# Routed tiles in the order of their first unit, results added by pairs of units

## The chip, the cores and the metric

The kernel runs on one core of one Trainium2 chip. The metric is the device time of one execution in microseconds (us). The profile calls TensorE's matmuls PE and its weight loads PEld, VectorE DVE, ScalarE ACT, GpSimd POOL and SyncE SP; SPq and POOLq are the instructions of their sequencers, the DMA issues among them.

## What is computed

`x` has 16 x 128 tokens of 256 numbers, all float32. A convolution layer (short cross-attention by a Toeplitz product, with a skip term) is added to `x`; then a mixture of experts on the layer-normed result:

```python
scores = softmax(xt @ Wg.T)                       # 2048 tokens, 16 experts in 4 groups
topi = 4 best experts out of the 2 best groups
h = silu(einsum('td,eid->eti', xt, W1)) * einsum('td,eid->eti', xt, W3)   # INTER = 176
expert_out = einsum('eti,edi->etd', h, W2)
y = einsum('etd,te->td', expert_out, combine)     # combine: the score of a chosen expert
z = silu(xt @ Ws1.T) * (xt @ Ws3.T) @ Ws2.T       # shared expert, all tokens
x = x + (y + z)
```

Each token goes to four experts, so 8192 rows are routed.

## The kernel before

The tokens are cut into 16 units of 128 (`UNITS`). The program has three stages.

**Convolution (0 to about 137 us).** For each unit: layer norm, Toeplitz matmuls, sum, second layer norm; the router's logits and, in batches of four units, the four choices of each token, the rank of each choice within its expert and the scatter of the token's row (256 values, 16 weights, 16 destinations) to a region of `rows_scratch` in HBM that belongs to the expert (`scatter`, L599, GpSimd).

**Shared expert and map (to about 217 us).** `up_shared`, `silu_shared`, `hidden_shared`, `down_shared` and `add_z` compute z for all units and add it to `resid`. Between them VectorE works out the map of the routed tiles, in an order that is written out by hand (L1009 to L1052): `rows_per_expert` counts each expert's rows and tells SyncE where a padding block goes behind them (`pad_at`, L336); the other functions write, for each of 80 tile numbers, the expert (`tile_e`) and the first row (`tile_row`). An expert with n rows has n/128 tiles, rounded up. Tiles go by expert: all of expert 0, then expert 1. Numbers beyond the last filled tile point to a block of empty rows. `last_sends` adds to `tile_row` how many scatters of each of four buffers must have been sent before results may be read.

**Routed tiles (from about 217 us).** 79 tiles (`LIVE`) are run, the first 64 (`RINGED`) in a loop of four, the last 15 (`LAST`) unrolled. For a tile SyncE gathers 128 rows (L348; the last ones ahead of time, L353), TensorE transposes, multiplies by `w13` (L1213) and `w2` (L1270) of the tile's expert, ScalarE and VectorE do the activation, and GpSimd scatters the 128 result rows to `y_scratch` by an indirect DMA (L658). In the unrolled part the product of the activation moves to GpSimd (L667), and VectorE only picks weights and destinations (`take_last`, L1065) and writes two lists of destinations (L1079), one after the fourth and one after the fifteenth tile.

`y_scratch` has four slots a token, one for each chosen expert, in the order of the experts. After the gather of tile 64, SyncE reads slot k of all tokens as eight DMAs of 256 KB, once all tiles are sent that can write to slot k; VectorE adds each piece to `resid` (L1090); after the last slot SyncE stores `resid` by pairs of units (L377), and waits for all stores and all 79 scatters (L381):

```python
for k in range(TOPK):
    sends = [sp.value_load(tile_row[...]) for b in range(DEPTH)]      # L367
    for b in range(DEPTH):
        sp.wait_ge(y_sent[b], sends[b])                               # L371
    for i in range(PARTS):
        sp.dma_start(slot_parts[k][i], y_v[k, :, 2 * i:2 * i + 2, :]) # L374
```

An engine runs its instructions in the order written, so a wait holds everything behind it on that engine. SyncE issues all plain DMAs, GpSimd all indirect ones.

Of the kernel before, what the change touches and what calls it, by code (L numbers as in the profile page):

```python
# [63 lines left out]
SOON = 4  # L64


def build(nc, x_d, ctx_d, ctxt_d, ctxr_d, toep_d, bias_d, wg_d, w13_d, w2_d, ws13_d, ws2_d, out_d):
# [3 lines left out]
    with ExitStack() as ctx:  # L71
# [47 lines left out]
        io_j = sb("io_j", [1, E])  # L119
        io_t = sb("io_t", [1, TILES])  # L120
# [6 lines left out]
        tile_row = sb("tile_row", [1, TILES + TOPK * DEPTH], I32)  # L127
# [9 lines left out]
        wide_m = kv_flat[0:1, 2048:2048 + TILES * E].rearrange("p (t e) -> p t e", e=E)  # L137
        meta = kv_flat[0:1, 2048 + TILES * E:2048 + TILES * (E + 6)].rearrange("p (i t) -> p i t", i=6)
# [24 lines left out]
        def parts(*mems):  # L163
            return [mem[:, at:at + 2 * L].rearrange("p (u l) -> p u l", u=2)
                    for mem, n in mems for at in range(0, n * 2 * L, 2 * L)]

        slot_parts = [parts((wide_rep, PARTS)), parts((xn_tr_all[:].rearrange("p u b n -> p (u b n)"), PARTS)),
                      parts((kv_flat, PARTS)),
                      parts((prod[:].rearrange("p g h l -> p (g h l)"), 4), (ws13[:].rearrange("p b w n -> p (b w n)"), 2),
                            (ctx_n[:].rearrange("p q l -> p (q l)"), 1), (ctx_tr[:].rearrange("p q b n -> p (q b n)"), 1))]  # L170

# [6 lines left out]
        logit_ps = bank[7][:, 256:256 + E]  # L178
        rank_ps = [bank[i][:, at:at + NE].rearrange("p (t e) -> p t e", e=E) for i, at in
# [24 lines left out]
        counted, pad_ready = sem("counted"), sem("pad_ready")  # L204
# [12 lines left out]
        slot_in = [sem(f"slot_in{s}") for s in range(TOPK - 1)]  # L217
        part_in = [sem(f"part_in{i}") for i in range(PARTS)]
# [52 lines left out]
        C_IDENT, C_SUM, C_BLOCKS, C_ALL = 4, 5, 8, 21  # L271
# [3 lines left out]
        def _(sp):  # L275
# [269 lines left out]
        def _(pool):  # L545
# [57 lines left out]
            def routing_constants():  # L603
# [10 lines left out]
                done(nc.gpsimd.iota(io_j[:], [[P, E]], base=0, channel_multiplier=0, **exact))  # L614
                done(nc.gpsimd.iota(io_t[:], [[1, TILES]], base=0, channel_multiplier=0, **exact))
# [66 lines left out]
        def _(dve):  # L682
# [176 lines left out]
            cnt, tiles_e = meta[:, 0, 0:E], meta[:, 0, E:2 * E]  # L859
            upto = [meta[:, 1, 0:E], meta[:, 1, E:2 * E]]  # L860
# [505 lines left out]
```

## Time and profile before

| | |
|---|---|
| time, median of 3 (lowest to highest) | 426.32 us (425.06 to 426.63) |
| time of the profiled execution | 425.99 us |
| its span, first to last instruction | 424.2 us |
| mean granted TensorE clock | 0.987 of full speed |
| busy: PE, PEld, DVE, ACT, POOL | 94%, 70%, 55%, 42%, 47% of the span |
| DMA | 79.69 MB, 188 GB/s on average |

Busy shares are means over the three stages. Register, semaphore and DMA-issuing instructions of a sequencer are not counted as busy; a row of SPq in a timeline gives the issue of a DMA, not its transfer. Several instructions of one line that follow each other stand in one row, with their count behind the x.

### The profile page before, as it was taken

The page shows a single profiled execution, that of the slowest core. Times are in us where ns is not written, and L with a number is a line of the kernel's source. Part 1 is how long each engine was busy: PE and PEld are TensorE (multiplying, and loading weights), DVE is VectorE, ACT ScalarE, POOL GpSimd, SP SyncE. Part 2 cuts the span into 40 slices and gives each one's busy share as a digit, 9 for nine tenths or more (in the row PEclk, how much of TensorE's full clock was granted, in tenths as well). Part 3 has the DMA queues.
Part 4 walks back from the last instruction along what each step waited for, and adds up shares of the span by engine and source line. Part 5 has one row for each costly group of instructions (what it writes and reads, how often), then busy time and mean ns, then how long its engine had stood idle before and what let it go on. Part 6 is the DMA issues. An engine that isn't in the chain of part 4 may idle for free.

```text
span 424.2 us, 9273 instructions
## 1 busy us (share of the span) xinstructions
PE 399.4 (94%) x2157; PEld 296.0 (70%) x2158; DVE 234.4 (55%) x596; ACT 177.2 (42%) x543; POOL 198.2 (47%) x247
## 2 busy tenths in 40 slices
PE   7999999989999899679889999999999999999993
PEld 7888888877787455335567777777777777777772
DVE  3675779888786526409624444444444444443982
ACT  5357575646443530100113334434343434346662
POOL 3254323357786567556102344334433433346874
PEclk9999999999999999998999999999999999999998
DMA  7956645549769984244322443434344344378768
GB/s 262 357 189 186 227 149 209 202 155 296 284 243 364 298 311 170 105 155 167 111 71 86 129 128 123 128 123 132 119 128 133 122 126 137 121 244 264 251 207 301
DMA packets 45914, 79.69 MB, mean 188 GB/s; under 512 B 6144, under 2 KB 35168, under 8 KB 43840
## 3 DMA queue, kind: packets, MB, share of 16 engines
q1 hardware_dynamic: 39024, 59.57, 44.0%
q0 software_dynamic: 6864, 19.80, 12.0%
q8 instruction: 13, 0.21, 0.2%
q14 instruction: 13, 0.11, 0.1%
HBM read 54.95 MB, written 24.40 MB: 187 GB/s over the span
## 4 chain that ended last, share of the span: by engine, by line
PE 83%; another core or an unknown queue 5%; DVE 5%; issue 4%; POOLq 1%; ACT 1%; POOL 1%; DVEq 0%
PE heads L1213 21%; PE bank L1270 15%; PE heads L1121 12%; PE heads L1248 7%; PE heads L1123 6%; PE heads L1223 4%; PE bank L1236 4%; PE bank L1135 4%; PE bank L1260 3%; DVE kv L689 2%; PE bank L1146 2%; PE heads L1184 1%; PE bank L1162 1%; POOLq L666 1%
## 5 line engine op out<-in xcount | busy, mean ns | idle before, releaser
L658 POOL DMA_INDIRECT y_scratch<-toep,dest_i x64 | 61.7, 964 | 117.8 <-DVE dest_i L994 113.2
L1213 PE MATMUL heads<-w,toep 128*128 x316 | 106.7, 460 | 1.6 <-ACT toep L467 1.1
L1270 PE MATMUL bank<-w,toep 88*128 x316 | 81.3, 380 | 0.0
L1121 PE MATMUL heads<-toep,kv 128*128 128x256 f32 x256 | 77.9, 386 | 3.6 <-DVE kv L689 2.2
L599 POOL DMA_INDIRECT rows_scratch<-rows,slot_i x64 | 64.0, 1000 | 28.0 <-issue 20.8
L1213 PEld LDWEIGHTS heads<-w,toep 128*128 128x128 f32 x316 | 53.7, 190 | 19.0 <-issue 2.3
L473 ACT ACTIVATE toep<-heads 128x176 f32<-128x176 f32 x79 | 25.1, 318 | 78.0 <-PE heads L1213 78.0
L1270 PEld LDWEIGHTS bank<-w,toep 88*128 88x128 f32 x316 | 53.8, 190 | 4.7
L1123 PEld LDWEIGHTS heads<-toep,kv 128*128 128x128 f32 x256 | 48.6, 190 | 6.6
L718 DVE TENSOR_TENSOR prod<-heads,ctx_rep 128x1024 f32<-128x1024 f32 x32 | 39.0, 1220 | 23.2 <-PE bank L1135 20.8
L1248 PE MATMUL heads<-xn_tr_all,ws 128*128 128x512 f32 (+1 forms) x96 | 46.6, 629 | 3.5 <-DVE ctx_rep L972 3.2
L1123 PE MATMUL heads<-toep,kv 128*128 128x128 f32 x256 | 49.2, 274 | 0.0
L964 DVE COPY toep<-heads 88x256 f32<-88x256 f32 x64 | 26.9, 421 | 32.5 <-PE heads L1223 31.5
L479 ACT ACTIVATE toep<-bank 128x256 f32<-128x256 f32 x79 | 30.3, 384 | 34.0 <-issue 21.0
L1121 PEld LDWEIGHTS heads<-toep,kv 128*128 128x128 f32 x256 | 38.8, 192 | 4.5 <-issue 2.3
L957 DVE SCALAR_TENSOR_TENSOR toep<-toep,heads 128x176 f32<-128x176 f32 x64 | 25.4, 397 | 29.2 <-ACT toep L473 22.7
L1248 PEld LDWEIGHTS heads<-xn_tr_all,ws 128*128 128x128 f32 (+1 forms) x96 | 17.9, 193 | 24.8 <-issue 20.3
L689 DVE TENSOR_TENSOR kv<-bank,ctx_tr 128x2048 f32<-128x2048 f32 x15 | 34.2, 2283 | 0.3 <-issue 0.3
L467 ACT ACTIVATE toep<-bank 128x256 f32<-128x256 f32 x79 | 30.2, 383 | 8.2 <-PE bank L1236 8.2
L1223 PE MATMUL heads<-ident,toep 128*88 128x128 f32 x158 | 30.4, 272 | 0.7 <-POOL toep L667 0.7
L1236 PEld LDWEIGHTS bank<-ident,toep 128*128 128x128 f32 x130 | 18.3, 141 | 16.7 <-issue 9.9
L987 DVE COPY toep<-toep 128x2 f32 x64 | 11.6, 181 | 32.9 <-issue 22.0
(152 smaller groups left out, 488.8 us busy)
## 6 DMA issues: line engine op xcount, KB each, us to landing
ctx_rep<-ctxr_in SPq DMA_DIRECT2D x16, 1024.0 KB
toep<-rows_scratch SPq DMA_DIRECT2D x65, 144.0 KB
w<-w_in SPq DMA_DIRECT2D x16, 352.0 KB
w<-w_in SPq DMA_DIRECT2D x16, 176.0 KB
rows_scratch<-pad_row SPq DMA_DIRECT2D x17, 144.0 KB
ctx_tr<-ctxt_in SPq DMA_DIRECT2D x16, 128.0 KB
toep<-toep_in SPq DMA_DIRECT2D x4, 512.0 KB, 7.0
ctx_n<-ctx_in SPq DMA_DIRECT2D x16, 128.0 KB, 2.1
```

The costliest lines, as they stand in the source:

```text
L479: nc.scalar.activation(y_sb[b], dn_ps[p], ACT.Copy).then_inc(y_ready, 1)
L599: pool.indirect_dma_start(rows_d, bass.IndirectOffsetOnAxis(ap=slot_i[:, u, k:k + 1].bitcast(U32), axis=0), rows[:, u, :], None).then_inc( ...
L658: pool.indirect_dma_start(y_d, bass.IndirectOffsetOnAxis(ap=dest.bitcast(U32), axis=0), y_sb[b], None).then_inc(y_sent[b], 16)
L689: nc.vector.tensor_tensor(kv[:, u % 2, :, :].rearrange("p b (g i j) -> p (b g) i j", i=C, j=C), tr_ps.rearrange("p b (g i) -> p (b g) i", ...
L718: nc.vector.tensor_tensor(prod[:, par, :, :], y_ps[par], ctx_rep[:, u % 2, par::2, :], ALU.mult).then_inc(prod_ready, 1)
L1121: nc.tensor.matmul(y_ps[par][:, i, :], kv[:, q, 0, h * P:(h + 1) * P], toep[:, q * HH + h, :], start=True, stop=False)
L1123: last = nc.tensor.matmul(y_ps[par][:, i, P:], kv[:, q, 1, h * P:(h + 1) * P], toep[:, q * HH + h, 0:P], start=False, stop=True)
L1213: last = nc.tensor.matmul(up_ps[p], x_tr[p][:, blk, :], w13[:, bass.ds(e, 1), blk, :].rearrange("p a n -> p (a n)"), start=blk == 0, stop= ...
L1223: last = nc.tensor.transpose(ht_ps[p][:, c, :], hid[p][:, c * HI:(c + 1) * HI], ident[:])
L1236: last = nc.tensor.transpose(xt_ps[p][:, blk, :], src[:, blk * P:(blk + 1) * P], ident[:])
L1248: last = nc.tensor.matmul(bank[2 * (s % 2) + w][0:rows_c, :].rearrange("p (u n) -> p u n", u=GT), ws13[:, blk, w, c0:c0 + rows_c], xn_tr_a ...
L1270: last = nc.tensor.matmul(dn_ps[p], hid_tr[p][:, c, :], w2[:, bass.ds(e, 1), c, :].rearrange("p a n -> p (a n)"), start=c == 0, stop=c == 1)
```

## The change

The routed tiles go in the order of the unit in which their first row lies, experts mixed; within a unit by expert. A tile begins in unit u for expert e when the expert's count of rows passes a multiple of 128 there. When all tiles that begin in units 0 to u are sent, all results of these units are in `y_scratch`. So results are read by spans: seven pairs of units and two single units (`SPANS`). For a span SyncE loads four values, waits, and reads all four slots; VectorE sums them as (p0 + p1) + (p2 + p3) and adds them to `resid` (`add_up`); SyncE stores the span, two spans behind the reads (`AHEAD`). Two of the nine `add_up` stand among the `take_last`. Reads keep their place behind the gather of tile 64.

The new map is worked out on 128 partitions with 16 x 16 values each, by scans over units, and the two lists of 80 entries, one entry a partition, are turned to one row by two transposes on TensorE (`tile_lists`), placed behind `up_shared(10)`. `LIVE`, `RINGED` and the loop over tiles are unchanged.

```diff
--- before.py
+++ after.py
+SPANS = tuple((2 * i, 2) for i in range(PARTS - 1)) + ((UNITS - 2, 1), (UNITS - 1, 1))
+AHEAD = 2
+ROUND = float(3 << 22)
...
-        tile_row = sb("tile_row", [1, TILES + TOPK * DEPTH], I32)
+        tile_row = sb("tile_row", [1, TILES + len(SPANS) * DEPTH], I32)
...
-        slot_parts = [parts((wide_rep, PARTS)), parts((xn_tr_all[:].rearrange("p u b n -> p (u b n)"), PARTS)),
...
+        slot_parts = [[mem[:, u0 % 2:u0 % 2 + n, :] for mem in pair_parts[u0 // 2]] for u0, n in SPANS]
+        map_ps = [bank[7][0:1, at:at + TILES] for at in (288, 288 + TILES)]
...
@@ -362,21 +371,29 @@
-            for k in range(TOPK):
-
-                sends = [sp.value_load(tile_row[0:1, TILES + k * DEPTH + b:TILES + k * DEPTH + b + 1],
-                                       min_val=16 * (UNITS // DEPTH) * (k + 1), max_val=16 * (TILES // DEPTH))
-                         for b in range(DEPTH)]
+            def read_back(i):
+
+                u0, units = SPANS[i]
+                sends = [sp.value_load(tile_row[0:1, TILES + i * DEPTH + b:TILES + i * DEPTH + b + 1],
+                                       min_val=16, max_val=16 * (TILES // DEPTH)) for b in range(DEPTH)]
                 for b in range(DEPTH):
                     sp.wait_ge(y_sent[b], sends[b])
-                for i in range(PARTS):
-                    landed = part_in[i] if k == TOPK - 1 else slot_in[k]
-                    sp.dma_start(slot_parts[k][i], y_v[k, :, 2 * i:2 * i + 2, :]).then_inc(landed, 16)
-            for i in range(PARTS):
+                for k in range(TOPK):
+                    sp.dma_start(slot_parts[i][k], y_v[k, :, u0:u0 + units, :]).then_inc(part_in[i], 16)
+
+            def store(i):
+                u0, units = SPANS[i]
                 sp.wait_ge(finished, i + 1)
-                sp.dma_start(out_d[2 * i:2 * i + 2].rearrange("u p l -> p u l"), resid[:, 2 * i:2 * i + 2, :]
-                             ).then_inc(out_sent, 16)
-            sp.wait_ge(out_sent, 16 * PARTS)
+                sp.dma_start(out_d[u0:u0 + units].rearrange("u p l -> p u l"), resid[:, u0:u0 + units, :]).then_inc(out_sent, 16)
+
+            for i in range(len(SPANS)):
+                read_back(i)
+                if i >= AHEAD:
+                    store(i - AHEAD)
+            for i in range(len(SPANS) - AHEAD, len(SPANS)):
+                store(i)
+            sp.wait_ge(out_sent, 16 * len(SPANS))
             for b in range(DEPTH):
                 sp.wait_ge(y_sent[b], 16 * ((LIVE - 1 - b) // DEPTH + 1))
...
@@ -856,69 +871,76 @@
             def rows_per_expert():
                 dve.wait_ge(counted, 1)
-                then(nc.vector.tensor_reduce(cnt, count_ps[0:1].rearrange("p t e -> p e t"), AX_X, ALU.add))
-                nc.vector.tensor_tensor(pad_at[:], cnt, io_reg[0:1, :], ALU.add).then_inc(pad_ready, 1)
+                then(nc.vector.tensor_copy(cnt, count_ps.rearrange("p t e -> p e t")))
+                for at in range(0, E, TB):
+                    last = nc.vector.tensor_tensor_scan(upto[:, at:at + TB, :].rearrange("p e u -> p (e u)"), go_on[:],
+                                                        cnt[:, at:at + TB, :].rearrange("p e u -> p (e u)"), 0.0,
+                                                        ALU.mult, ALU.add)
+                then(last)
+                nc.vector.tensor_tensor(pad_at[:], upto[0:1, :, UNITS - 1], io_reg[0:1, :], ALU.add).then_inc(pad_ready, 1)
-            def tiles_per_expert():
...
+            def tile_starts():
+
+                then(nc.vector.tensor_scalar(full, upto, 1.0 / P, ROUND, ALU.mult, ALU.add))
+                then(nc.vector.tensor_scalar(full, full, ROUND, float(P), ALU.subtract, ALU.mult))
+                then(nc.vector.tensor_tensor(short, full, upto, ALU.is_lt))
+                then(nc.vector.scalar_tensor_tensor(first, short, float(P), full, ALU.mult, ALU.add))
+                then(nc.vector.scalar_tensor_tensor(full, first, float(-P), cnt, ALU.add, ALU.add))
+                then(nc.vector.tensor_tensor(starts, in_units(full), in_units(upto), ALU.is_ge))
+            def tile_places():
...
+            def tile_owners():
...
+                nc.vector.scalar_tensor_tensor(own[4], own[0], float(REGION), own[1], ALU.mult, ALU.add
+                                               ).then_inc(owners_ready, 1)
+            def last_sends():
...
+            def tile_map():
+
+                dve.wait_ge(map_done, 1)
+                then(nc.vector.tensor_copy(tile_e[:], map_ps[0]))
+                nc.vector.tensor_scalar(tile_row[:, 0:TILES], map_ps[1], float(E * REGION), None, ALU.add).then_inc(map_ready, 1)
...
@@ -1029,22 +1051,18 @@
             hidden_shared(7)
-            tiles_per_expert()
-            running_tiles()
-            tile_owner()
+            tile_starts()
             hidden_shared(8)
-            count_owner()
+            tile_places()
+            tile_owners()
             hidden_shared(9)
             add_z(8)
             add_z(9)
-            tiles_before()
-            count_before()
+            last_sends()
             hidden_shared(10)
             add_z(10)
             add_z(11)
-            first_rows()
-            last_sends()
-            tile_experts()
+            tile_map()
             hidden_shared(11)
...
@@ -1069,6 +1087,19 @@
+            def add_up(i):
+
+                u0, units = SPANS[i]
+                p0, p1, p2, p3 = slot_parts[i]
+                to = resid[:, u0:u0 + units, :]
+                dve.wait_ge(part_in[i], 16 * TOPK)
+                nc.vector.tensor_tensor(p0, p0, p1, ALU.add)
+                nc.vector.tensor_tensor(p2, p2, p3, ALU.add).then_inc(added, 1)
+                dve.wait_ge(added, 2 * i + 1)
+                nc.vector.tensor_tensor(p0, p0, p2, ALU.add).then_inc(added, 1)
+                dve.wait_ge(added, 2 * i + 2)
+                nc.vector.tensor_tensor(to, to, p0, ALU.add).then_inc(finished, 1)
...
             for j in range(LAST):
                 take_last(j)
...
-            for k in range(TOPK):
-                if k < TOPK - 1:
-                    dve.wait_ge(slot_in[k], 16 * PARTS)
...
+                if j + 1 == SOON:
+                    add_up(0)
+                elif j == (SOON + LAST) // 2:
+                    add_up(1)
+            for i in range(2, len(SPANS)):
+                add_up(i)
...
@@ -1236,6 +1261,14 @@
+            def tile_lists():
+
+                pe.wait_ge(owners_ready, 1)
+                pe.wait_ge(logits_ready, UNITS)
+                for i in range(2):
+                    last = nc.tensor.transpose(map_ps[i], tmp[0:TILES, 3 + i:4 + i], ident[0:TILES, 0:TILES])
+                last.then_inc(map_done, 1)
...
                 if s < GROUPS * len(CHUNKS):
                     up_shared(s)
+                if s == 10:
+                    tile_lists()
```

## Rows read from the trace of the kernel before

**Rows 1.** The page, its head.

```profile
span 424.2 us, 9273 instructions
...
```

**Rows 2.** Stretches: length, busy of PE, PEld, DVE, ACT, POOL; clock, DMA, GB/s.

```profile
...
396.00:410.00 14.00, 14.00 (x70) 10.51 (x69) 12.25 (x18) 9.20 (x29) 11.12 (x12) 1.00 0.74 243
...
```

**Rows 3.** Timeline, POOL at the end: start us, duration us, what.

```profile
...
396.09 1.28 POOL L658 DMA_INDIRECT y_scratch<-toep,dest_last  x1 [0.16 <-issue]
397.40 0.70 POOL L667 TENSOR_TENSOR toep<-toep,skip 128x176 f32<-128x176 f32 x1
...
419.36 0.96 POOL L658 DMA_INDIRECT y_scratch<-toep,dest_last  x1 [0.30 <-issue]
```

**Rows 4.** SyncE's waits: for whom, us in total, times, longest.

```profile
...
SPq L381 <- DMA y_scratch<-toep,dest_last: 5.2, 1, 5.2
SPq L371 <- DMA y_scratch<-toep,dest_i: 2.6, 1, 2.6
...
```

**Rows 5.** Timeline of SyncE's DMA issues at the end.

```profile
...
370.81 0.34 SPq L348 DMA_DIRECT2D toep<-rows_scratch  x1
373.59 4.08 SPq L374 DMA_DIRECT2D ctx_rep<-y_scratch  x8
383.33 4.56 SPq L374 DMA_DIRECT2D xn_tr_all<-y_scratch  x8
...
406.48 2.00 SPq L374 DMA_DIRECT2D prod<-y_scratch  x4
...
410.58 7.06 SPq L377 DMA_DIRECT2D out<-resid  x8
```

**Rows 6.** Lines L353 and L377: issue ns, lowest/median/highest.

```profile
...
L353 SPq DMA_DIRECT2D rows<-rows_scratch x14: 347/348/348, 239.1 to 368.3; - x14
...
L377 SPq DMA_DIRECT2D out<-resid x8: 372/657/1041, 410.6 to 416.8; - x8
...
```

**Rows 7.** Timeline of VectorE at the end.

```profile
...
381.55 0.17 DVE L1079 CAST dest_last<-picked_last 128x4 int32<-128x4 f32 x1
...
390.76 0.17 DVE L1079 CAST dest_last<-picked_last 128x11 int32<-128x11 f32 x1
390.85 5.64 DVE L1090 TENSOR_TENSOR resid<-resid,ctx_rep 128x512 f32<-128x512 f32 x8
...
```

**Rows 8.** Timeline of all engines ahead of the routed loop.

```profile
...
175.03 0.40 DVE L865 TENSOR_REDUCE kv<-bank 1x16 f32<-1x256 f32 x1
...
176.11 2.83 PE L1260 MATMUL bank<-ws,kv 128*128 128x256 f32 x12 [3.08 <-issue]
...
211.25 3.64 SPq L348 DMA_DIRECT2D toep<-rows_scratch  x4
211.92 0.42 DVE L978 TENSOR_TENSOR resid<-bank,resid 128x256 f32<-128x256 f32 x1 [1.66 <-PE bank L1260]
...
215.62 1.91 PE L1308 MATMUL bank<-ident 128*128 128x128 f32 x16
...
```

**Rows 9.** DMA issues, one row: count, KB each, median us to landing.

```profile
...
ctx_n<-ctx_in SPq DMA_DIRECT2D x16, 128.0 KB, 2.1
...
```

**Rows 10.** Tile prod in the last stretch: reads of y_scratch.

```profile
...
DMA to landing us min/median/max: 3.0/3.3/3.6
```

**Rows 11.** Line L837, ns.

```profile
...
L837 DVE TENSOR_TENSOR_SCAN route_tmp<-go_on,sel_bf x4: 284/284/284, 87.9 to 167.6; 128x64 f32<-128x64 f32 x4
...
```

**Rows 12.** Lines L367 and L336, the value loads, ns.

```profile
...
L367 SPq TENSOR_LOAD <-tile_row x16: 135/273/816, 371.2 to 399.9; - x16
...
L336 SPq TENSOR_LOAD <-pad_at x16: 3/528/684, 175.8 to 207.2; - x16
...
```

**Rows 13.** Chain of waits ahead of the routed loop: start, us, what.

```profile
...
162.63 9.91 another core or an unknown queue
...
179.41 8.21 another core or an unknown queue
...
191.60 5.26 PE heads L1248 x8
...
```

More of the change, by code:

```diff
@@ L216, in build @@
         y_sent = [sem(f"y_sent{b}") for b in range(DEPTH)]
-        slot_in = [sem(f"slot_in{s}") for s in range(TOPK - 1)]
-        part_in = [sem(f"part_in{i}") for i in range(PARTS)]
+        part_in = [sem(f"part_in{i}") for i in range(len(SPANS))]
         added, finished = sem("added"), sem("finished")
@@ L857, in slots @@
                                       ).then_inc(slots_ready, 1)
-            cnt, tiles_e = meta[:, 0, 0:E], meta[:, 0, E:2 * E]
-            upto = [meta[:, 1, 0:E], meta[:, 1, E:2 * E]]
+            cnt, upto, full, short, first = by_expert
+            starts, place_of, owns = by_unit
+            own = [tmp[:, i:i + 1] for i in range(5)]
+            need = tmp[0:1, 16:16 + len(SPANS)]
+            after, left = (tmp[0:1, at:at + len(SPANS) * DEPTH].rearrange("p (i b) -> p i b", b=DEPTH) for at in (32, 96))
@@ L862, in rows_per_expert, with in_units @@
+            def in_units(m):
+                return m.rearrange("p e u -> p u e")
             def rows_per_expert():
                 dve.wait_ge(counted, 1)
[L865 to L874 removed]
@@ L876, in running_tiles @@
-            def running_tiles():
-                for i, sh in enumerate((1, 2, 4, 8)):
-                    a, b = upto[i % 2], upto[1 - i % 2]
-                    then(nc.vector.tensor_copy(b[:, 0:sh], a[:, 0:sh]))
-                    then(nc.vector.tensor_tensor(b[:, sh:], a[:, sh:], a[:, 0:E - sh], ALU.add))
-            def tile_owner():
-                then(nc.vector.tensor_tensor(wide_m, io_t[:].unsqueeze(2).to_broadcast([1, TILES, E]),
-                                             upto[0].unsqueeze(1).to_broadcast([1, TILES, E]), ALU.is_ge))
@@ new lines, in tile_places @@
+            def tile_places():
+                then(nc.vector.tensor_tensor_scan(place_of.rearrange("p u e -> p (u e)"),
+                                                  go_on[:, 1:2].to_broadcast([P, UE]),
+                                                  starts.rearrange("p u e -> p (u e)"), -1.0 - TOK, ALU.mult, ALU.add))
+                then(nc.vector.scalar_tensor_tensor(owns, place_of, io_tok[:, 0:1], starts, ALU.is_equal, ALU.mult))
+            def tile_owners():
+                a, c = (m.rearrange("p e u -> p (e u)").rearrange("p (u e) -> p u e", e=E) for m in (full, short))
+                nc.vector.tensor_tensor(a, owns, io_e[:].unsqueeze(1).to_broadcast([P, UNITS, E]), ALU.mult)
+                then(nc.vector.scalar_tensor_tensor(c, in_units(first), -1.0 * (P + E * REGION), owns, ALU.add, ALU.mult))
+                nc.vector.tensor_reduce(own[0], a.rearrange("p u e -> p (u e)"), AX_X, ALU.add)
+                nc.vector.tensor_reduce(own[1], c.rearrange("p u e -> p (u e)"), AX_X, ALU.add)
+                then(nc.vector.scalar_tensor_tensor(own[2], io_tok[:, 0:1], -1.0, place_of[:, UNITS - 1, E - 1:E],
+                                                    ALU.add, ALU.subtract))
+                nc.vector.scalar_tensor_tensor(own[3], own[2], 0.0, own[0], ALU.max, ALU.add)
+                nc.vector.scalar_tensor_tensor(own[4], own[0], float(REGION), own[1], ALU.mult, ALU.add
+                                               ).then_inc(owners_ready, 1)
@@ new lines, in last_sends @@
+            def last_sends():
+                for (u0, units), at in zip(SPANS, range(len(SPANS))):
+                    last = nc.vector.tensor_copy(need[:, at:at + 1], place_of[0:1, u0 + units - 1, E - 1:E])
+                then(last)
+                then(nc.vector.tensor_tensor(after, need.unsqueeze(2).to_broadcast([1, len(SPANS), DEPTH]),
+                                             io_e[0:1, 0:DEPTH].unsqueeze(1).to_broadcast([1, len(SPANS), DEPTH]),
+                                             ALU.subtract))
+                then(nc.vector.tensor_scalar(after, after, float(TOK + DEPTH), None, ALU.add))
+                then(nc.vector.tensor_scalar(left, after, 1.0 / DEPTH, ROUND, ALU.mult, ALU.add))
+                then(nc.vector.tensor_scalar(left, left, ROUND, float(DEPTH), ALU.subtract, ALU.mult))
+                then(nc.vector.tensor_tensor(after, left, after, ALU.is_gt))
+                then(nc.vector.scalar_tensor_tensor(left, after, -1.0 * DEPTH, left, ALU.mult, ALU.add))
+                then(nc.vector.tensor_scalar(tile_row[:, TILES:].rearrange("p (i b) -> p i b", b=DEPTH), left, 16.0 / DEPTH, None,
+                                             ALU.mult))
```

69 lines of the change are left out of this document (16 added, 53 removed).

## The prediction

> **What bounds the kernel now.** I read the last microseconds first, since the change rebuilds them. The profiled execution has a span of 424.2 us [rows 1] inside a time of 425.99 us; the median of the runs shown is 426.32. The sum below is made against 425.99 (1.8 us lie outside the span), and the 0.3 us to the median is noise here. The table of stretches shows TensorE busy for 14.00 of 14.00 us from 396 to 410, with the tiles in full flow [rows 2]: the 79 tiles follow each other at TensorE's pace. The change does not touch that work. Mixing experts only changes which slice of `w13` and `w2` a matmul reads, a slice that is already picked by a register for every tile, so I cost the new order of tiles itself at nothing.
>
> What ends the program? Seven of the 79 tiles hold no rows: running the reference's router on its drawn inputs gives 72 filled tiles. GpSimd still scatters all 79, the last at 419.36 [rows 3]. The queue's waits end with 5.2 us at L381 for that scatter [rows 4], so it is known to have landed at about 422.9 (the last store is issued until 410.58 + 7.06 = 417.64 [rows 5], plus 5.2), and 1.3 us later the span closes. The final read-back starts at 406.48 and the stores at 410.58 [rows 5]: both are over before 422.9. **So the read-back, add and store are already hidden behind seven empty tiles.** Making them earlier cannot shorten the span; making them late can lengthen it.
>
> **The tail of the change.** The new schedule helps only if SyncE gets to it. By the same router the tiles begun by the end of units 0 to 15 number 16, 16, 16, 23, 32, 32, 34, 39, 46, 48, 49, 56, 62, 64, 66, 72. So the first spans are complete early, but the reads stand in SyncE's program behind the gather of tile 64, which ends at 370.81 + 0.34 = 371.15 [rows 5], as before. From there SyncE now has, in one order, nine groups of four value loads, four reads each (36 reads where there were 32) and nine stores.
>
> Prices. *Value loads:* the first group runs from 371.15 to the first read at 373.59 without a wait, 2.44 us; the second from 373.59 + 4.08 = 377.67 to 383.33, less the 2.6 us wait, 3.0 us [rows 4, 5]. I take 2.44 for the first and 2.7 for the others. *Reads:* eight issues of 256 KB in 4.08, so 2.04 for four [rows 5]. For the two single-unit spans a 128-row DMA issues in 0.35 [rows 6]; with gaps 1.6 for four. *Stores:* 0.37 to 1.04, median 0.66 when back to back [rows 6]; spread out I take 0.55. *Adds:* eight adds of 512 columns take 5.64 [rows 7], 0.70 each; four with two waits on themselves 2.85. With 256 columns one costs 0.42 [rows 8], four about 1.75. *Landing of a read:* 2.1 for 128 KB alone [rows 9], at least 3.0 for 256 KB in this stretch [rows 10]; for the last of four half-size reads I take 2.8. *Landing of a store of 128 KB:* no row; the nearest is the last scatter of the same size, 422.9 - 419.36 = 3.5, of which 0.96 is GpSimd's own work [rows 3], so 2.6 after an issue of 0.35. The bounds are 2.1 and 3.5.
>
> VectorE's side: its fourth take and the first list end at 381.55 + 0.17 = 381.72, its eleven later ones and the second list at 390.93 [rows 7]. `add_up(0)` goes in at 381.72 (its data, issued by 375.6, has landed) and ends at 384.6; six more takes (six elevenths of 9.21, 5.0 us) and `add_up(1)` end at 392.4; the last five, the list and `add_up(2)` at 381.72 + 9.21 + 3 x 2.85 = 399.5.
>
> SyncE's side, all us: reads 0, 1, 2 issued by 375.6, 380.4, 385.1; store 0 by 385.7; reads 3 by 390.4; store 1 waits for `add_up(1)`, 393.0; reads 4 by 397.8; store 2 waits for `add_up(2)`, 400.1. From here nothing it meets is unfinished, and **SyncE itself is the chain**: reads 5 by 404.8, store 3 405.4, reads 6 410.1, store 4 410.7, reads 7 (half size) 415.0, store 5 415.5, reads 8 419.8. The 72nd tile, which reads 8 wait for, was already in by 406.48 before [rows 5], so that wait is free. Stores 6 and 7 go out while the last reads land: 419.45 + 2.8 = 422.25. `add_up(8)` ends at 424.0, its store lands at 424.0 + 0.35 + 2.6 = 426.95, and with the same 1.3 the span would be 428.25, that is **+4.1 us**.
>
> A side effect: the second list of destinations on VectorE now comes at 390.93 + 5.70 = 396.6, and GpSimd's scatter of tile 68, which started at 396.09 [rows 3], needs it. GpSimd is held by about 0.5 us; what queues behind it is its multiply for tile 71, which ran at 397.40 and ended at 398.10 [rows 3], and then TensorE's turn of that tile. Its period has idle time to give that back, and even a lost microsecond on TensorE stays under the later SyncE chain. Price nothing; without that slack at most 1 us, on a chain that no longer ends last.
>
> **The map.** In `rows_per_expert` a reduction of 0.40 gives way to a copy of 128 x 256 (0.42, as the 256-column read of PSUM) and four scans of 64 at 0.284 [rows 8, 11]; the small add behind it stays. That is +1.15, ahead of the `add_z(2)` that TensorE's matmul at 176.11 [rows 8] waits for. If all of it reaches TensorE it is 1.15; if the stall that follows swallows it, 0. I take 0.5. The two tiny transposes of `tile_lists` are new on TensorE: 16 transposes took 1.91 [rows 8], so 0.25 for two. The new map itself is shorter on VectorE than the old one, which had four operations of 1280 elements, but the chain of waits from 191.6 on runs through TensorE's own matmuls (5.26 us of them at once [rows 13]), and VectorE's map stands beside them, so I count no gain. The gathers start at 211.25, and TensorE wants the first tile when its warm-up transposes end, 215.62 + 1.91 = 217.5 [rows 8]; with 2 to 3 us for a landing [rows 9, 10] the pad writes, which start 1.15 later, stay hidden. Sum of the front: +0.75, bounds 0 and +1.4.
>
> Total: +4.1 + 0.75 = +4.8, so 425.99 + 4.8 = **430.8 us**, slower by 1.1%.
>
> **A rule against the trace.** The loads of `tile_row` took 135/273/816 ns (lowest, median, highest), those of `pad_at` in the pad loop 528 in the median [rows 12]. The Trainium skill (DMA: Bandwidth & Descriptors, Latency and other measured facts) puts a floor of about 600 ns under a tensor_load. By that page the 16 loads of the last four groups would cost about 5 us more than here, an estimate, and the time would be about 436. The trace does not agree for this line, where the median is under half of it, but the pad loop comes near.
>
> **Rivals.** *Dear loads:* if the loads cost what they did in the pad loop, 0.255 more each, the 16 on the chain add 4.1: 434.9. For it: each group stands behind a store and four reads, and the highest loads reach 816 [rows 12]. Against it: the median of the same line.
>
> *Hidden anyway (same):* SyncE at its cheapest (groups 2.44, reads 2.04 and 1.5, stores 0.37, both landings 2.1) ends reads 8 at 417.9 and the span at 425.0; without a cost in the front that is 426.8, within 0.5%. For it: every price has a row that low. Against it: all must be low together. The change then gives nothing, because the empty tiles end the program as before.
>
> *Faster:* the other side needs the front. The chain of waits holds 9.9 us before ScalarE's L487 at 172.5 and 8.2 us before VectorE's L978 at 187.6, "another core or an unknown queue" [rows 13]. VectorE's program just ahead of the second changes. If a stall of this kind fell away where the order shifts, 8.2 less in the front against +4.8: 422.6. It decides from 6.6 us saved. Against it: nothing in the change removes a transfer from that stretch.
>
> **How the numbers follow.** Forecast 0.56, dear loads 0.12, hidden anyway 0.22, faster 0.10. About 0.5%, 2.1 us, is what a measurement can tell from no change: slower begins at 428.5, faster below 424.2. So slower 0.68, same 0.22, faster 0.10. The forecast's own range, from high prices (groups 3.0, stores 0.66, landings 3.0 and 3.5, front +1.3), goes to about 434. The range given reaches over the hidden case and close to the dear loads, and leaves out faster and about half of the dear loads: 426.0 to 434.5.
>
> **What would show it.** Right: in the new trace the last store is issued after 423, the queue's last wait is for a store and not for a scatter; SyncE's reads come in nine groups about 5 us apart with no long wait after store 2; the routed loop keeps its pace; VectorE waits for reads between the last adds. Wrong: if the last wait is still the scatter's at about 423 (hidden), if groups are 6 us apart (dear loads), or if TensorE's warm-up transposes, at 215.6 before, come more than 2 us earlier or later (the front).

## The result and the profile after

| | kernel before | changed kernel |
|---|---|---|
| median of its runs, first measurement | 425.76 us | 431.99 us |
| ratio with 95% interval, first measurement | | 1.0103 [1.0052, 1.0154] |
| ratio with 95% interval, second measurement | | 1.0088 [1.0061, 1.0115] |
| profiled execution, its span | 425.99, 424.2 us | 428.49, 426.7 us |

The medians take in every execution, while the ratios leave out those in a slower state (four of the changed kernel's ten here), so they are not the quotients of the medians. The change costs about 1%, 3.7 to 4.4 us.

Where the time went is read with one measure: the **tail**, from the end of SyncE's gather of tile 64 (the last issue before the reads) to the end of the span. Before it was 424.2 - 371.15 = 53.1 us [rows 1, 5]. The timeline of SyncE's DMA issues in the changed kernel (start, duration, line, count) gives 426.7 - 369.53 = 57.2, **+4.1 us**:

```profile
369.19 0.34 SPq L357 DMA_DIRECT2D toep<-rows_scratch  x1
...
387.46 1.89 SPq L383 DMA_DIRECT2D xn_tr_all<-y_scratch  x4
390.45 0.38 SPq L388 DMA_DIRECT2D out<-resid  x1
393.79 1.90 SPq L383 DMA_DIRECT2D xn_tr_all<-y_scratch  x4
397.88 0.38 SPq L388 DMA_DIRECT2D out<-resid  x1
401.27 2.58 SPq L383 DMA_DIRECT2D kv<-y_scratch  x4
...
407.66 2.09 SPq L383 DMA_DIRECT2D kv<-y_scratch  x4
...
413.66 1.76 SPq L383 DMA_DIRECT2D prod<-y_scratch  x4
...
419.02 1.49 SPq L383 DMA_DIRECT2D prod<-y_scratch  x4
420.56 4.42 SPq L388 DMA_DIRECT2D out<-resid  x3
```

The reads (L383), which were over when the first store went out at 410.58 before [rows 5], now end at 420.51, and the issue of the last store ends at 424.98. Ahead of stores 1 and 2 there are gaps of 1.1 us (389.35 to 390.45) and 2.2 us (395.69 to 397.88): these stores wait for `add_up`, as VectorE's timeline below shows. GpSimd's last scatter comes as long after the gather of tile 64 as before: 417.54 - 369.53 = 48.0 against 48.2 [rows 3, 5]. TensorE's pace is untouched; what ends the program is new. SyncE's waits (for whom, us in total, times, longest) say it:

```profile
SPq L388 <- DVE resid L1101: 3.1, 1, 3.1
...
SPq L74 <- DMA out<-resid: 1.2, 1, 1.2
```

The 3.1 us are the last store's wait for the last `add_up`; the list does not hold the gaps ahead of stores 1 and 2. The 5.2 us for the scatter [rows 4] are gone. The last wait is for a store (L74 is the helper that closes the program). The chain of waits, cut to 405 to 427 us, is SyncE's own work: its value loads (L378) and its read issues (L383) hold half of that stretch, and only then come the last landing and VectorE.

```profile
by line: SPq L378 32.4%; SPq L383 19.1%; DMA prod<-y_scratch 12.9%; issue 12.7%; SPq L388 4.1%; DVE prod L1099 2.0%; DVE prod L1096 1.9%; DVE resid L1101 1.9%; DVE prod L1097 1.6%; SPq L381 0.6%
...
405.01 1.04 SPq L378
...
420.08 2.83 DMA prod<-y_scratch
...
424.19 0.43 DVE resid L1101
```

VectorE's timeline shows both halves. `add_up(2)` ends at 397.85 and store 2 starts at 397.88, so up to there SyncE follows VectorE; afterwards VectorE idles for reads (in brackets the idle time ahead and what ended it):

```profile
394.44 0.17 DVE L1110 CAST dest_last<-picked_last 128x11 int32<-128x11 f32 x1
394.53 0.68 DVE L1096 TENSOR_TENSOR ctx_rep<-ctx_rep 128x512 f32<-128x512 f32 x1
...
396.57 1.28 DVE L1101 TENSOR_TENSOR resid<-resid,ctx_rep 128x512 f32<-128x512 f32 x1
...
407.92 0.69 DVE L1096 TENSOR_TENSOR kv<-kv 128x512 f32<-128x512 f32 x1 [3.21 <-DMA kv<-y_scratch]
...
414.20 0.74 DVE L1096 TENSOR_TENSOR kv<-kv 128x512 f32<-128x512 f32 x1 [3.17 <-DMA kv<-y_scratch]
...
422.94 0.43 DVE L1096 TENSOR_TENSOR prod<-prod 128x256 f32<-128x256 f32 x1 [3.12 <-DMA prod<-y_scratch]
```

### The profile page after: what moved, and what is told of

Its sections match the earlier page's. It is cut to its first block, busy times and chain, and to the rows that moved or that the text cites. A ratio compares the mean times of both kernels' runs of the same rounds, so it can differ in the third digit from the quotient of the medians.

```text
span 426.7 us, 9357 instructions
## 1 busy us (share of the span) xinstructions
PE 399.5 (94%) x2159; PEld 297.0 (70%) x2160; DVE 233.6 (55%) x612; ACT 177.2 (42%) x543; POOL 195.7 (46%) x245
## 4 chain that ended last, share of the span: by engine, by line
PE 72%; SPq 10%; issue 5%; DVE 5%; DMA 3%; ACT 2%; another core or an unknown queue 2%; POOL 0%; DVEq 0%; POOLq 0%; ACTq 0%
PE heads L1238 17%; PE bank L1303 12%; PE heads L1146 12%; PE heads L1281 7%; PE bank L1293 6%; PE heads L1148 6%; SPq L378 4%; SPq L383 4%; PE bank L1160 4%; PE bank L1261 3%; PE heads L1248 3%; DMA toep<-toep_in 2%; PE bank L1171 2%; DVE kv L704 2%
## 5 line engine op out<-in xcount | busy, mean ns | idle before, releaser
L616 POOL DMA_INDIRECT rows_scratch<-rows,slot_i x64 | 62.7, 980 | 30.3 <-issue 19.3
L1148 PEld LDWEIGHTS heads<-toep,kv 128*128 128x128 f32 x256 | 48.6, 190 | 6.6
L1281 PE MATMUL heads<-xn_tr_all,ws 128*128 128x512 f32 (+1 forms) x96 | 43.4, 596 | 0.0
L1146 PEld LDWEIGHTS heads<-toep,kv 128*128 128x128 f32 x256 | 38.8, 192 | 4.3 <-DVE kv L704 2.2
L1281 PEld LDWEIGHTS heads<-xn_tr_all,ws 128*128 128x128 f32 (+1 forms) x96 | 17.2, 184 | 19.3 <-issue 18.8
```

The costliest lines, as they stand in the source:

```text
L616: pool.indirect_dma_start(rows_d, bass.IndirectOffsetOnAxis(ap=slot_i[:, u, k:k + 1].bitcast(U32), axis=0), rows[:, u, :], None).then_inc( ...
L1146: nc.tensor.matmul(y_ps[par][:, i, :], kv[:, q, 0, h * P:(h + 1) * P], toep[:, q * HH + h, :], start=True, stop=False)
L1148: last = nc.tensor.matmul(y_ps[par][:, i, P:], kv[:, q, 1, h * P:(h + 1) * P], toep[:, q * HH + h, 0:P], start=False, stop=True)
L1281: last = nc.tensor.matmul(bank[2 * (s % 2) + w][0:rows_c, :].rearrange("p (u n) -> p u n", u=GT), ws13[:, blk, w, c0:c0 + rows_c], xn_tr_a ...
```

## The experiments

Ratios are against the kernel before on the same chip. In the table, the columns behind the tail are us after the gather of tile 64: the end of the last read's issue, and the starts of the last store's issue and of the last scatter.

| kernel | ratio | tail | reads out | last store issued | last scatter |
|---|---|---|---|---|---|
| before | | 53.1 | 39.4 | 45.7 | 48.2 |
| before, again | | 52.6 | 38.8 | 44.8 | 48.2 |
| changed | 1.0103 [1.0052, 1.0154] | 57.2 | 51.0 | 55.1 | 48.0 |
| changed, again | 1.0088 [1.0061, 1.0115] | 56.3 | 49.6 | 54.2 | 48.3 |
| ahead8 | 0.9957 [0.9925, 0.9989] | 52.0 | 41.4 | 47.0 | 47.9 |
| ahead3 | 1.0020 [0.9979, 1.0062] | 53.2 | 46.7 | 51.1 | 48.6 |
| one_load | 0.9971 [0.9945, 0.9998] | 52.5 | 42.4 | 48.1 | 48.8 |
| unit_read | 1.0005 [0.9973, 1.0036] | 54.1 | 46.5 | 52.0 | 48.4 |
| all3 | 0.9976 [0.9949, 1.0003] | 52.6 | 36.0 | 44.4 | 48.9 |
| before_72 | 0.9896 [0.9869, 0.9922] | 50.0 | 38.9 | 44.8 | 31.0 |
| after_72 | 0.9941 [0.9909, 0.9972] | 52.5 | 46.8 | 50.4 | 30.9 |
| all3_72 | 0.9766 [0.9709, 0.9822] | 44.9 | 35.2 | 40.9 | 32.4 |
| before_scans | 1.0070 [1.0039, 1.0101] | 52.9 | 38.9 | 45.4 | 48.8 |
| map_late | 1.0104 [1.0065, 1.0144] | 56.9 | 50.5 | 54.8 | 48.7 |

**Stores out of the way of the reads.**

```diff
-AHEAD = 2
+AHEAD = 8
```

> All reads of the changed kernel go out before any store; nothing else moves. Tails are counted from the end of the gather of tile 64, which is free of the front: 53.05 us before, 57.15 after. SyncE as the chain: with no store and no wait for VectorE between the reads they are all issued about 44 us after that gather, the last store is issued by about 50, and the last scatter ends the program again: a tail of 52 to 53.5, so 4 to 5 us less than the changed kernel, level with the one before. Rival, the transfers are the limit (reads of 1 MB a span at some 200 GB/s): the reads land later instead, and the tail stays at 56 to 57.

Measured: tail 52.0, ratio 0.9957. All stores go out behind the last read, and SyncE again waits for the scatter:

```profile
403.97 6.04 SPq L383 DMA_DIRECT2D prod<-y_scratch  x8
410.05 6.40 SPq L388 DMA_DIRECT2D out<-resid  x9
```

```profile
SPq L398 <- DMA y_scratch<-toep,dest_last: 2.8, 1, 2.8
```

The nine groups of loads and the 36 reads are all still there, and yet the reads are out 9.6 us earlier. Of these the gaps ahead of stores 1 and 2 are 3.3, and the issues of the six stores ahead of the last read 2.6. The same 36 value loads are cheaper too, 9.7 us in sum against 13.2. So the loads and reads alone do not make the tail; the stores between them do, with their waits, which hold all later reads, and their own issues. The rival, transfers as the limit, expected a tail of 56 to 57.

**One step of that.** The same constant at 3 lets one more span of reads pass.

```diff
-AHEAD = 2
+AHEAD = 3
```

> The stores stand three spans behind the reads instead of two. In the changed kernel SyncE was held 1.1 us at store 1 and 2.1 us at store 2 for VectorE's adds, 3.2 us in all, and reads 8 were issued 51.0 us after the gather of tile 64. Theory A (the wait for VectorE and SyncE's own issue work both count): the 3.2 us and one store of 0.6 leave the path of the reads, so reads 8 are out by about 47.2 us after that gather and the tail is 53 to 54.5 us, ratio to the kernel before 1.000 to 1.004. Rival B (only the issue work counts, the waits are made up for elsewhere): reads 8 at about 50.4, tail about 56.6, ratio about 1.009. Rival C (the waits alone make the tail long): the scatter ends the program, tail 52 to 52.5, ratio about 0.996.

Measured: reads out at 46.7 and tail 53.2, as theory A had it (47.2; 53 to 54.5). Its profiled execution lost 3.6 us among the first routed tiles in a stretch of lower granted clock (0.53 in the mean from 217 to 228 us); the tail, counted from later, is not touched by that. The list of SyncE's waits shows both ends close together:

```profile
SPq L388 <- DVE resid L1101: 2.8, 1, 2.8
SPq L74 <- DMA out<-resid: 0.9, 1, 0.9
SPq L398 <- DMA y_scratch<-toep,dest_last: 0.3, 1, 0.3
```

After the last add it still meets a scatter that has not landed (0.3 us). One place in the order of one queue carries most of the loss.

**Less issue work.** The four buffers' counts are replaced by one, to which all four are waited for (a little later than needed):

```diff
-                sends = [sp.value_load(tile_row[... + b ...]) for b in range(DEPTH)]
+                sends = [sp.value_load(tile_row[0:1, TILES + i * DEPTH:TILES + i * DEPTH + 1], ...)] * DEPTH
```

> One value load a span where there were four: all four buffers wait for the same count, that of the first buffer, which is the highest. SyncE as the chain: three loads with their register work cost 1.7 to 2 us a span, so the four groups behind store 2 give back 7 us, more than the 4 us by which the tail is too long; the scatter ends the program again, tail 52 to 54. Rival, the loads run beside something else that is waited for (landing, adds): tail 56 to 57.

Measured: tail 52.5, ratio 0.9971. Three loads less in each group shorten the distance between the stores behind store 2 from about 5.9 us to between 3.1 and 4.1, and SyncE's listed waits for VectorE grow from 3.1 to 8.0 us:

```profile
396.45 0.38 SPq L388 DMA_DIRECT2D out<-resid  x1
397.55 1.94 SPq L383 DMA_DIRECT2D kv<-y_scratch  x4
399.53 0.48 SPq L388 DMA_DIRECT2D out<-resid  x1
400.74 2.84 SPq L383 DMA_DIRECT2D kv<-y_scratch  x4
403.62 0.49 SPq L388 DMA_DIRECT2D out<-resid  x1
```

```profile
SPq L388 <- DVE resid L1101: 8.0, 4, 3.9
```

Behind store 2 the chain is therefore SyncE's issue work, and shortening it ends the loss as well. Next, fewer reads of the same bytes: one DMA a unit brings all four slots (span 0 keeps its four reads; the count that VectorE waits for follows).

```diff
-                for k in range(TOPK):
-                    sp.dma_start(slot_parts[i][k], y_v[k, :, u0:u0 + units, :]).then_inc(part_in[i], 16)
+                for u in range(u0, u0 + units):     # spans 1 to 8
+                    sp.dma_start(mem[:, :, u % 2, :], y_v[:, :, u, :].rearrange("k p l -> p k l")).then_inc(part_in[i], 16)
```

> Spans 1 to 8 are read by one DMA a unit that takes all four slots (512 rows of 1 KB) where there were four a span: 20 read issues in place of 36, the same rows and bytes. If an issue costs by the DMA (0.47 each), the chain behind store 2 loses 2 x 0.9 and 2 x 1.4 us: tail about 53. If it costs by the row, 128 rows 0.35 and 256 rows 0.47 say 0.24 + 0.0009 a row, so 512 rows 0.7: a pair 1.4 in place of 1.9, a single 0.7 in place of 1.6, together 2.8 less: tail about 54.5. If issue does not count: 57.

Measured: tail 54.1, between the two expectations and nearer to the one by rows. The rows of the issues decide otherwise: a read of 512 rows takes 0.36 to 0.44 us in the median, about what one of 256 takes in the changed kernel (0.47), so the issue goes by the DMA.

```profile
L388 SPq DMA_DIRECT2D xn_tr_all<-y_scratch x4: 359/434/512, 386.0 to 394.3; - x4
...
L388 SPq DMA_DIRECT2D prod<-y_scratch x2: 360/364/368, 411.0 to 415.2; - x2
```

From store 2 (397.88 here too) to the last read it is then 17.7 us instead of 22.6. The tail falls by 3.1 and not by all of these 4.9: the larger reads of the last two spans take 4.1 us to land, where those of 128 KB in the changed kernel took 2.0 to 2.8, and store 2 goes out 0.5 us later after the gather of tile 64 (28.8 against 28.35).

```profile
DMA to landing us min/median/max: 4.1/4.1/4.1
```

**All three edits together.**

> The three edits together (all reads ahead of the stores, one load a span, one read a unit). If the empty tiles hide everything behind them, it is no faster than the first two alone: tail 52 to 53.5, level with the kernel before. If the tail of the kernel before still had exposed reading in it, below 51.

Measured: tail 52.6, and the reads are out at 36.0, earlier than in any other kernel of 79 tiles, for nothing: SyncE then waits 6.6 us for the last scatter. With 79 tiles about 52 us is the floor that the empty tiles set.

```profile
SPq L404 <- DMA y_scratch<-toep,dest_last: 6.6, 1, 6.6
```

**The empty tiles taken away.** To show what the new order is worth when nothing hides it, `LIVE` is set to 72 (the map for other inputs can need 79, so these three kernels fit these inputs alone). The rows of all 79 tiles are still gathered.

```diff
-LIVE = TILES - 1
+LIVE = 72
```

> The kernel before with 72 tiles, without the seven empty ones (right for these inputs alone). The read of the last slot waits for the 72nd tile as before, so if the empty tiles only covered it, the tail shrinks little: reads from 406.5, stores until 417.6, landing and close about 421, a tail of about 50, 3 us less than 53.05. If the tiles set the end by themselves: seven times 2.49, a tail of 36.

> The changed kernel with 72 tiles. SyncE as the chain: the tiles were not what ended it, so the tail stays at 56 to 57, 6 to 7 us longer than that of the kernel before with 72 tiles. Rival, contention with the empty tiles' scatters makes the changed tail long: it falls by several us.

> The changed kernel with the three edits and 72 tiles. The 72nd tile's result lands about 35 us after the gather of tile 64; behind it stand one load, a read of one unit, four small adds and a store of 128 KB: about 9 us. Tail 44 to 46, 4 to 6 us less than the kernel before with 72 tiles, 7 to 9 less than with 79. If VectorE's 36 adds or the transfers pile up instead: 48 or more.

Measured: before_72 has a tail of 50.0, only 3.1 us shorter though its last scatter comes 17.2 us earlier: now the read-back by slots is exposed, and SyncE's last wait is 4.2 us for a store.

```profile
SPq L72 <- DMA out<-resid: 4.2, 1, 4.2
```

For after_72 a tail of 56 to 57 was expected, and 52.5 came: **a miss**. With eight unrolled tiles instead of 15 VectorE has seven takes less before `add_up(2)`, which ends at 390.57, before SyncE gets to store 2 at all. Stores 1 and 2 no longer wait, and store 2 goes out 24.8 us after the gather of tile 64 instead of 28.3. From store 2 to the last store it is 25.6 us, against 26.8 and 25.7 in the two profiles of the changed kernel, so the rival, contention with the empty tiles' scatters, explains at most 1.2 us. The expectation had left out that VectorE holds stores 1 and 2 in the changed kernel. all3_72 meets its expectation: 44.9, ratio 0.9766. So the order by units does allow an earlier end, 5 us earlier than before_72 (whose ratio is 0.9896), once its read-back is cheap and nothing follows it.

**The front.** Two of these runs are the kernels before and after once more, unaltered:

> The kernel before, profiled once more, as a second sample of its front. If the front is the same each time, the warm-up transposes ahead of the routed loop start at 215.6 again, and the changed kernel's 213.8 is the change; if the stalls there move from execution to execution, it differs by a microsecond or more.

> The changed kernel unaltered, once more, for its front. Theory A (scans passed on in full, as ten scans in the kernel before showed, and no gain from the shorter map): tail +4.4 and front +0.9, ratio about 1.0125. Rival B (the shorter map gives back about what the scans cost): ratio 1.009 to 1.0105. In either case the tail is 57 us, and the start of the warm-up transposes may differ by a few us from the 213.7 of the first profile, as it did between two executions of the kernel before (215.6 and 211.9).

The other two load VectorE with scans whose result is unused, one where the change adds its scans, one where the old map's last three functions stood:

```diff
             def rows_per_expert():          # before_scans, in the kernel before
+                for _ in range(10):
+                    then(nc.vector.tensor_tensor_scan(flat(8), go_on[:], go_on[:], 0.0, ALU.mult, ALU.add))
                 dve.wait_ge(counted, 1)
...
             def tile_map():                 # map_late, in the changed kernel
+                for _ in range(8):
+                    then(nc.vector.tensor_tensor_scan(flat(8), go_on[:], go_on[:], 0.0, ALU.mult, ALU.add))
                 dve.wait_ge(map_done, 1)
```

> The kernel before with ten more scans of 64 columns (result unused) ahead of its count of rows per expert, each waiting for the one before it: about 10 x 0.32 = 3.2 us of VectorE ahead of add_z(2), some three times what the change adds there. Theory of the forecast (0.5 of 1.15 us reaches the end): +1.4 us, ratio about 1.0033. Rival 1 (all of it reaches the end): +3.2 us, ratio about 1.0075. Rival 2 (a stall that follows swallows it, as the changed kernels' fronts, which were no longer than before, suggest): ratio 0.999 to 1.001.

> The changed kernel with eight more scans of 64 columns (result unused) at the place where tile_map stands between add_z(11) and hidden_shared(11): about 8 x 0.32 = 2.6 us of VectorE, close to what the old map's three functions took at that place. Theory A (the old map stood on the path there, and the new one gives these microseconds back): the warm-up transposes come about 2.6 us later in relation to the shared expert, tail unchanged at about 57 us, ratio to the kernel before about 1.016. Rival B (VectorE has slack there, and the forecast was right to count no gain): ratio as the changed kernel had it, 1.010.

Measured: before_scans 1.0070, that is 3.0 us (1.7 to 4.3 by the interval) for 3.21 us of scans. Rival 2 is out, half of the scans' time lies just outside the interval, and rival 1, that all of it reaches the end, fits best. The changed kernel's copy and four scans are the same kind of delay, and their rows in VectorE's timeline are 0.42 and 0.84 us:

```profile
174.36 0.42 DVE L886 COPY kv<-bank 128x256 f32<-128x256 f32 x1
174.81 0.84 DVE L888 TENSOR_TENSOR_SCAN kv<-go_on,kv 128x64 f32<-128x64 f32 x4
175.69 0.17 DVE L892 TENSOR_TENSOR pad_at<-kv,io_reg 1x16 int32<-1x16 f32 x1
175.78 0.73 DVE L1000 TENSOR_TENSOR resid<-bank,resid 128x256 f32<-128x256 f32 x2
```

From the first of them to `add_z(2)` it is 1.42 us where it was 0.53 [rows 8 for the start, 175.56 for the end], so +0.89, and by before_scans all or most of it should reach the end. The second measurement of the changed kernel, 1.0088, has 3.7 us in all, and its tail is 3.2 to 3.7 us longer than the two of the kernel before: next to nothing is left for the front, though the interval is 1.1 us to either side. So something may give the 0.9 us back. The profiles show where the first routed tile starts, as seen from the end of `pad_at`, which has the same place in VectorE's order in every kernel (all times us after it, except the first column):

| kernel | `pad_at` ends at | gather of tile 0 issued | warm-up transposes end | first tile on TensorE |
|---|---|---|---|---|
| before | 175.63 | 35.6 | 41.9 | 41.7 |
| before, again | 174.19 | 35.4 | 39.6 | 39.4 |
| before_72 | 174.71 | 36.7 | 41.9 | 41.7 |
| changed | 175.85 | 37.6 | 39.8 | 39.8 |
| changed, again | 176.29 | 38.1 | 38.7 | 40.3 |
| one_load | 174.91 | 36.4 | 39.7 | 39.5 |
| unit_read | 176.72 | 36.4 | 38.7 | 38.6 |
| all3 | 175.52 | 36.6 | 38.6 | 38.7 |
| map_late | 177.21 | 37.8 | 42.7 | 42.5 |

Two chains end here. TensorE's runs through the shared expert to the warm-up transposes (38.6 to 39.8 in the changed kernels without added scans, 39.6 to 41.9 before). Three things lengthen it, and not the same ones in every execution:

```profile
191.60 5.26 PE L1248 MATMUL heads<-xn_tr_all,ws 128*128 128x512 f32 x8 [3.19 <-DVE ctx_rep L972]
...
209.58 0.68 DVE L972 TENSOR_TENSOR kv<-prod,heads 96x512 f32<-96x512 f32 x1 [0.58 <-ACT prod L487]
...
210.32 5.46 PE L1260 MATMUL bank<-ws,kv 128*128 128x256 f32 x24 [1.40 <-DVE kv L972]
```

These lines are of the first profile of the kernel before. The first thing is the wait of 3.19 us for VectorE in the first line, ahead of the old map's functions; before_72 has it too (3.03 us), while before_again, before_scans and all ten profiles with the new map lack it. What holds VectorE there the trace does not say ("another core or an unknown queue" [rows 13]), and whether the change removes it is not shown.

The second thing is the granted clock, at 0.5 of full speed (1.2 GHz) for a stretch of every front: behind the wait above, eight matmuls took 5.26 us where 3.60 is usual.

The third is the old map. In the first profile it cost nothing, since `hidden_shared(11)` stands behind it and waits 0.58 us for ScalarE, the second line above. In the second profile `hidden_shared(11)` follows about 3 us of operations on one partition without a gap, and TensorE waits 2.42 us for it where it waited 1.40, so 1.0 us more (1.2 in before_scans):

```profile
202.79 0.22 DVE L899 TENSOR_TENSOR kv<-io_t,kv 1x80 f32<-1x80 f32 x1
...
205.69 0.23 DVE L921 TENSOR_TENSOR tile_e<-kv 1x80 int32<-1x80 f32 x1
205.85 0.67 DVE L972 TENSOR_TENSOR kv<-prod,heads 96x512 f32<-96x512 f32 x1
```

In the changed kernel it is two operations, and `hidden_shared(11)` waits for ScalarE:

```profile
206.09 0.22 DVE L942 CAST tile_e<-bank 1x80 int32<-1x80 f32 x1
206.34 0.23 DVE L943 TENSOR_SCALAR tile_row<-bank 1x80 int32<-1x80 f32 x1
207.70 0.68 DVE L994 TENSOR_TENSOR kv<-prod,heads 96x512 f32<-96x512 f32 x1 [1.13 <-ACT prod L504]
```

So VectorE has slack there, and the 2.56 us of scans of map_late reach TensorE by only 1.3 us (a wait of 2.66 instead of 1.40). Its 42.7 has another 1.5 us from the 24 matmuls behind that wait, which took 6.95 us instead of 5.46 with the granted clock at 0.5 from 210.9 to 214.3:

```profile
211.22 6.95 PE L1295 MATMUL bank<-ws,kv 128*128 128x256 f32 x24 [2.66 <-DVE kv L996]
```

The other chain is SyncE's: 16 padding blocks, then the gathers. Where about 2.2 us are needed from the gather's issue to the first tile, the kernel before has 6.1, 4.0 and 5.0, so 1.8 to 3.9 to spare. In the changed kernels this chain has become the bound, or nearly: in seven of the ten the first tile starts 2.1 to 2.2 us behind the gather. In the second profile of the changed kernel TensorE stands still for it:

```profile
213.12 1.91 PE L1343 MATMUL bank<-ident 128*128 128x128 f32 x16
216.56 0.44 PE L1261 MATMUL bank<-ident,toep 128*128 128x128 f32 x2 [1.52 <-DMA toep<-rows_scratch]
```

So in the traces TensorE's chain is shorter with the new map, by the old map's 1.0 to 1.2 us or by the unexplained wait of about 3 us, and the padding chain, which starts 0.9 us later, cuts this gain off. The times do not show a gain: map_late, whose first tile comes 2.2 to 2.7 us later behind `pad_at` than in the changed kernel's two profiles, measured 1.0104 against 1.0103 and 1.0088. Its theory A (1.016) lies outside the interval, and rival B (1.010) fits. The intervals are 0.3 to 0.5% to either side, and its profiled execution was 2.3 us above the median of its runs. How much arrives on average stays open, between nothing and about 1.5 us.

## Why the prediction was right, and where it was not

Forecast 430.8 us, 1.1% slower; measured 1.0103 and 1.0088, inside the range.

- **What ends the program.** Borne out: the empty tiles hid the old read-back, and the new one is long enough to come out from under them. The last wait is for a store, the last store is issued after 423, VectorE waits for reads between the last adds, and the routed loop keeps its pace. The hidden rival falls with the last wait; ahead8, one_load and all3 are what it would have looked like. The faster rival falls by the time. Of its two unexplained waits [rows 13], the 9.9 us near 162 are there again, with 9.8, in the second profile of the changed kernel; the 8.2 us before VectorE's L978 are in none of the changed kernels' profiles, but the second profile of the kernel before lacks them too.
- **VectorE lets store 2 go.** Forecast 399.5 - 371.15 = 28.35 us after the gather of tile 64, measured 397.88 - 369.53 = 28.35 (28.5 in the second profile).
- **SyncE's chain behind it: mis-sized.** From there to the last read it was to be 20.3 us and was 22.6, **+2.3**. The load groups took 3.0 to 3.4 us, not 2.7. The line of value loads has a median like that of before [rows 12], but the last 16 average 436 ns, because single ones took up to 1036:

```profile
L378 SPq TENSOR_LOAD <-tile_row x36: 14/270/1036, 369.6 to 418.1; - x36
```

  By the Trainium skill (DMA: Bandwidth & Descriptors, Latency and other measured facts), with its floor of about 600 ns, these 16 loads would have added about 5 us, an estimate; a median of 270 ns does not agree with that floor.

  The rival of dear loads had half a point: 16 x (0.436 - 0.273) = 2.6 us of its 4.1. Its sign was half met as well: the last groups of reads start 6.4, 6.0 and 5.4 us apart, where the prediction named about 5 for itself and 6 for dear loads.
- **The last landing and the close: mis-sized the other way.** From the end of the last store's issue to the end of the span the forecast had 2.6 + 1.3 = 3.9 us, both terms taken from a scatter of GpSimd; a store of SyncE took 426.7 - 424.98 = 1.7, of which the 1.2 us of the last wait. That is **-2.2**. The tail of +4.1 us came out as forecast only because these two misses cancel, which is luck.
- **GpSimd's scatter of tile 68.** Right to price at nothing: it started 25.9 us after the gather of tile 64 instead of 24.9 [rows 3, 5], held by VectorE's list of destinations, and the last scatter is no later.

```profile
395.40 1.30 POOL L673 DMA_INDIRECT y_scratch<-toep,dest_last  x1 [1.65 <-DVE dest_last L1110]
```

- **The front: one step too low, one open, one wrong.** "If the stall that follows swallows it, 0. I take 0.5": too low; VectorE is 0.9 us later, and by before_scans such a delay is passed on whole, or nearly. "So I count no gain": not settled. In the first profile the old map indeed cost nothing; in two others it held TensorE by 1.0 and 1.2 us, and the wait of about 3 us near 191, which is in no profile of the changed kernels, has no shown cause. And the pad writes did not "stay hidden": they are now what the first tile waits for, by 1.5 us in one profile. The sum was to be +0.75 and is near 0, give or take 1.5 us.
- **What would make it wrong** named warm-up transposes more than 2 us off 215.6. The kernel before itself has them at 215.62, 211.87 and 214.68 in three profiles (the third is before_72), so this mark could not tell a change of 2 us.

## What to carry to other kernels

A store that waits for an add, put between reads on one queue, makes every later read wait for that add: count its place in the queue before the bytes it saves, and move it behind the reads (ahead8, at 0.9957 of the kernel before, with an interval that ends at 0.9989; measured on these inputs only). Before making work earlier, ask what ends the program; here seven empty tiles did, and only without them did the new order end 5 us earlier than the old one (all3_72, with the three edits, against before_72, for these inputs alone). When a chain gets shorter, look at how much slack the next one had: the padding chain had 1.8 to 3.9 us in three profiles, and in seven of the ten profiles with the new map the first tile waits for it or starts just as it ends.

## What the runs showed of the hardware

- The same kernel's front moves by almost 4 us from one execution to the next (start of the warm-up transposes at 215.62 and 211.87). Ahead of the routed tiles the granted clock is 0.5 of full speed (1.2 GHz) from 147.0 to 150.4 and from 191.4 to 194.8 in the first, and from 175.4 to 178.8 alone in the second. TensorE had idled for 3 to 4 us up to the matmuls at 191.6 and at 174.7, about where it fell, but an idle of 3.08 us ahead of 176.11 in the first brought no such fall. The wait of 3.19 us ahead of 191.6 is in the first alone. A mark in a single profile is no measure of a microsecond in this stage.
- A value load on SyncE costs more than its row: in the changed kernel the next one starts at least 0.5 us after it (0.27 the load, 0.15 an operation on registers, the rest gaps), and single loads in the stretch with reads in flight took 0.7 to 1.0 us.
- The issue of a read on SyncE's queue costs 0.36 to 0.47 us in the median, whether it has 128, 256 or 512 rows, with single ones up to 1.5 us. Fewer and larger reads spare SyncE, but land later (4.1 us against 2.0 to 2.8).
- A store of 128 KB is done 1.3 us after its issue ends (the wait of 1.2 us), where a scatter of the same size by GpSimd took 3.5 us from its start [rows 3, 4].
